# First attention: the values of two key tiles in one block of 256 columns

**Profiler page.** One profiled execution on the slowest core, in us unless ns is written; L12 is line 12 of the kernel. 1 busy time (PEld: TensorE's weight loads), 2 busy tenths in 40 slices (PEclk: granted clock), 3 DMA queues, 4 the chain that ended last, 5 costly groups with the idle time before them and its releaser, 6 DMA issues.

```text
span 914.3 us, 16239 instructions
## 1 busy us (share of the span) xinstructions
PE 875.8 (96%) x6172; PEld 400.6 (44%) x6172; DVE 633.6 (69%) x1100; ACT 585.8 (64%) x1014; POOL 127.8 (14%) x184
## 2 busy tenths in 40 slices
PE   5799999999999999899999999999999999999997
PEld 2122222232222223688888853333334633333396
DVE  5999999989999992475575576555554555555543
ACT  4069998889999999522233357666775267766722
POOL 0023024403000012022323301001100010000000
PEclk8579999999999999999999999999999999999999
DMA  2301111001101002011113626404500143000001
GB/s 58 41 2 29 15 25 20 3 2 25 20 2 37 2 2 96 1 35 50 39 53 61 101 38 85 50 3 66 74 0 7 30 60 45 1 1 1 1 1 47
DMA packets 33436, 28.06 MB, mean 31 GB/s; under 512 B 3856, under 2 KB 32976, under 8 KB 33360
## 3 DMA queue, kind: packets, MB, share of 16 engines
q1 hardware_dynamic: 29400, 23.42, 14.4%
q10 hardware_dynamic: 3960, 3.61, 2.6%
HBM read 9.52 MB, written 1.05 MB: 12 GB/s over the span
## 4 chain that ended last, share of the span: by engine, by line
PE 52%; ACT 2%; DVE 2%; issue 1%; DMA 1%; ACTq 0%; DVEq 0%
PE bank L1364 15%; PE pair L1092 9%; PE pair L1346 8%; PE bank L1104 6%; PE bank L1316 4%; PE bank L1373 4%; PE bank L1412 3%; PE bank L213 2%; PE pair L1630 1%; PE bank L1644 1%; ACT probs L1442 1%; DMA first_arena<-parts 1%; ACT work L1457 0%; PE bank L319 0%; PE bank L139 0%
## 5 line engine op out<-in xcount | busy, mean ns | idle before, releaser
L823 DVE TENSOR_REDUCE tops<-pair 128x1 f32<-128x1024 f32 x256 | 295.8, 1218 | 17.5 <-PE pair L518 14.5
L719 ACT ACTIVATE probs<-bank 128x512 f32<-128x512 f32 x512 | 274.9, 596 | 27.8 <-PE bank L541 23.9
L1442 ACT ACTIVATE probs<-pair 128x1024 f32<-128x1024 f32 x192 | 151.0, 812 | 73.6 <-PE pair L1346 73.2
L550 PE MATMUL bank<-probs,v_op 128*32 128x256 f32 x2048 | 164.2, 393 | 5.5 <-ACT work L732 5.1
L1364 PE MATMUL bank<-probs,v_sb 128*64 128x512 f32 (+3 forms) x768 | 165.5, 511 | 0.0
L518 PE MATMUL pair<-k_op,first_arena 56*128 56x512 bf16 x480 | 148.8, 392 | 3.6 <-DVE tops L823 1.6
L541 PE MATMUL bank<-first_arena,k_op 59*128 59x512 bf16 x480 | 147.9, 382 | 0.0
L1136 ACT ACTIVATE work<-pair 128x512 f32<-128x512 f32 x64 | 37.9, 598 | 99.1 <-PE pair L1092 95.8
L1530 DVE TENSOR_SCALAR probs<-probs 128x1024 f32<-128x1024 f32 (+3 forms) x160 | 84.7, 529 | 23.8 <-ACT probs L1442 23.0
L1092 PE MATMUL pair<-x_parts,w_parts 128*128 128x512 f32 x384 | 98.9, 406 | 1.1 <-DVE work L1171 1.1
L1525 DVE SCALAR_TENSOR_TENSOR probs<-probs,tri 128x256 f32<-128x256 f32 x128 | 54.7, 428 | 62.7 <-ACT probs L1442 61.0
(11 more groups left out here) (155 smaller groups left out, 810.8 us busy)
## 6 DMA issues: line engine op xcount, KB each, us to landing
second_arena<-parts SPq DMA_DIRECT2D x48, 128.0 KB, 4.2
first_arena<-parts SPq DMA_DIRECT2D x49, 64.0 KB
first_arena<-parts ACTq DMA_DIRECT2D x24, 128.0 KB, 4.6
first_arena<-parts SPq DMA_DIRECT2D x24, 128.0 KB, 4.4
w_up<-gate_w SPq DMA_DIRECT2D x16, 128.0 KB, 2.4
w_up<-up_w SPq DMA_DIRECT2D x16, 128.0 KB, 2.5
w_down<-down_w SPq DMA_DIRECT2D x16, 128.0 KB, 2.7
x<-x_in SPq DMA_DIRECT2D x4, 256.0 KB, 3.6
```

The source lines that it names most:

```text
L550: mm = nc.tensor.matmul(banks[2][32 * h:32 * h + 32, cols], v_op[:, tile, :], probs[:, 2 * (kt % 2) + h // 2, h % 2, cols], start=(kt == 0 ...
L719: nc.scalar.activation(probs[:, 2 * (kt % 2) + h // 2, h % 2, :], bank[:, :], ACT.Exp, scale=SCALE0 / COPIES0).then_inc(s_exp, 1)
L823: nc.vector.tensor_reduce(tops[:, u, t, h:h + 1], pair_banks[turn % 2][:, :, :], axis=AX.XY, op=ALU.max).then_inc(s_red, 1)
L1442: nc.scalar.activation(probs[:, i % 4, :, q0:CH], pair_banks[i % 2][:, :, q0:CH], ACT.Square, bias=1.0, scale=0.25).then_inc(s_square, 1)
```

**Old kernel.**

| what | value |
|---|---|
| median of 3 runs | 918.02 us (916.15 to 921.96) |
| profiled execution | 916.03 us, span 914.3 us |
| TensorE (PE) busy | 875.8 us, 96% |
| VectorE (DVE) busy | 633.6 us, 69% |
| ScalarE (ACT) busy | 585.8 us, 64% |
| stretch 200 to 300 us | PE 98.22, DVE 96.31, ACT 92.22 us busy, clock 1.00 |
| scores L541, x480 | 147.9 us |
| maxima L518, x480 | 148.8 us |
| values L550, x2048 | 164.2 us |
| exponentials L719, x512 | 274.9 us, 596 ns each |
| reductions L823, x256 | 295.8 us, 1218 ns each |

**Computes.**

```python
def _L0_attn_ref(x, Wq, Wk, Wv):          # x is layer-normed, (2, 1024, 128)
    q = (x @ Wq.T).reshape(B, S, 16, 8).transpose(0, 2, 1, 3)
    k = x @ Wk.T                          # (2, 1024, 8)
    v = x @ Wv.T
    dist = jnp.einsum('bhqd,bkd->bhqk', q, k) * scale
    dist = jax.nn.softmax(dist, axis=-1)
    att = jnp.einsum('bhqk,bkd->bhqd', dist, v)
    return att.transpose(0, 2, 1, 3).reshape(B, S, DIM_V)
...
x = x + _L0_attn_ref(_layernorm(x), Wq, Wk, Wv)
x = x + mixture of 8 experts, top 2
x = x + second attention (16 heads, Taylor features)
x = x + dense feed-forward
```

**Modification.** The values of key tiles 2j and 2j+1 form one block on half of the queries' columns. The block of the left half is issued in the even step 2j+2, that of the right half in the odd step 2j+3; each stands where the first value block of a step stood, and the second place is empty. A second buffer of the size of `probs` keeps the exponentials of four key tiles, and the waits count pairs of key tiles.

```diff
+    more_probs = sb("more_probs", [P, 4, 2, CH])
...
+    PAIRS_OF_TILES = KT // 2
...
+    def weight(kt, h):
+
+        return (probs, more_probs)[kt % 4 // 2][:, 2 * (kt % 2) + h // 2, h % 2, :]
...
-        def values(u, kt, half):
-
-            pe.wait_ge(s_exp, u * EXPS + HG * (kt + 1))
-            tile = (u // (UNITS // 2)) * KT + kt
+        def values(u, j, half):
+
+            pe.wait_ge(s_exp, u * EXPS + HG * 2 * (j + 1))
             cols = slice(HALF_CH * half, HALF_CH * (half + 1))
-            for h in range(HG):
-                mm = nc.tensor.matmul(banks[2][32 * h:32 * h + 32, cols], v_op[:, tile, :],
-                                      probs[:, 2 * (kt % 2) + h // 2, h % 2, cols],
-                                      start=(kt == 0 and half == 0), stop=(kt == KT - 1 and half == 1))
+            for kt in (2 * j, 2 * j + 1):
+                tile = (u // (UNITS // 2)) * KT + kt
+                for h in range(HG):
+                    mm = nc.tensor.matmul(banks[2][32 * h:32 * h + 32, cols], v_op[:, tile, :], weight(kt, h)[:, cols],
+                                          start=(kt == 0 and half == 0), stop=(kt == KT - 1 and half == 1))
             if half:
                 mm.then_inc(s_pv, 1)
...
-            def part_of_values(kt, half):
-                if kt:
-                    if kt == 1 and u and half == 0:
+            def part_of_values(kt):
+
+                if kt >= 2:
+                    if kt == 2 and u:
                         pe.wait_ge(s_pvcopy, u)
-                    values(u, kt - 1, half)
+                    values(u, kt // 2 - 1, kt % 2)
                 elif u:
-                    values(u - 1, KT - 1, half)
+                    values(u - 1, PAIRS_OF_TILES - 1, kt)
...
                 part_of_maximum(kt, 1)
-                part_of_values(kt, 0)
+                part_of_values(kt)
                 scores(u, kt, 2)
                 part_of_maximum(kt, 2)
                 scores(u, kt, 3)
                 part_of_maximum(kt, 3)
-                part_of_values(kt, 1)
...
-                if h == 0 and not (u == 0 and kt < 2):
-                    act.wait_ge(s_pv, u * KT + kt - 1)
+                if h == 0 and kt % 2 == 0 and not (u == 0 and kt < 4):
+                    act.wait_ge(s_pv, u * PAIRS_OF_TILES + kt // 2 - 1)
...
-                if kt == 0 and u:
+                if kt == 1 and u:
                     result(u - 1)
```

More of the change, by code:

```diff
@@ L663, in tensor @@
         for half in range(2):
-            values(UNITS - 1, KT - 1, half)
+            values(UNITS - 1, PAIRS_OF_TILES - 1, half)
         outputs(UNITS - 1)
@@ L715, in exponentials @@
                 act.wait_ge(s_sc, u * EXPS + HG * kt + h + 1)
-                if h == 0 and not (u == 0 and kt < 2):
-                    act.wait_ge(s_pv, u * KT + kt - 1)
+                if h == 0 and kt % 2 == 0 and not (u == 0 and kt < 4):
+                    act.wait_ge(s_pv, u * PAIRS_OF_TILES + kt // 2 - 1)
                 bank = ring_bank("score", EXPS * u + HG * kt + h)
-                nc.scalar.activation(probs[:, 2 * (kt % 2) + h // 2, h % 2, :], bank[:, :], ACT.Exp,
+                nc.scalar.activation(weight(kt, h), bank[:, :], ACT.Exp,
                                      scale=SCALE0 / COPIES0).then_inc(s_exp, 1)
@@ L728, in result @@
         def result(u):
-            act.wait_ge(s_pv, KT * (u + 1))
+            act.wait_ge(s_pv, PAIRS_OF_TILES * (u + 1))
             if u:
```

**After the run.** Slower: a run takes 3.7% more time than it did.

The kernel takes 951.59 us (950.95 to 955.27) against 918.13 us for the kernel before in the same comparison: the ratio is 1.0367, with a 95% interval of 1.0324 to 1.0411. That is 33 us slower. The profiled execution's span went from 914.3 to 949.2 us. The mean granted clock was 0.978 before and 0.977 after, so the clock is not the cause.

What follows compares the result with a forecast made beforehand. VectorE was taken to bind at 19.3 us a unit, saving at most 0.6 of 19.9 us, about 8 us over 14 units. Less up to 0.4 us a unit, 2 to 8 us remained: 912 us, between 904 and 921.

Steps and rivals of the forecast that it cites:

- The doubled block takes 1.0 to 1.07 us instead of twice 0.57: First attention, TensorE's values: a further round adds only about 0.22 to 0.25 us to a block, so one doubled block is shorter.
- TensorE gains about 0.2 us a key tile: First attention: one of two turns between scores and values in each key tile goes, giving TensorE 1.6 us a unit.
- VectorE, at 19.3 us a unit, then binds: First attention: VectorE keeps 16 reductions of 1.17 us plus about 0.6 us, so at most 0.6 of 19.9 us is gained.
- The doubled block holds back the next two scores, about 0.1 us per two key tiles: First attention, even key tiles: block awaits the last exponential, then delays scores 1 us; costs 0.4 us a unit at worst.
- Slower if ScalarE starves by 0.35 us at every even key tile, then about 930 us: First attention: starvation passes to the maxima, costing 0.8 us a unit; chance of slower by over 1%: 0.13.
- ScalarE's exponentials come every 0.55 us, so that it is almost level with the other engines: First attention, steady stretch: ScalarE needs 2.2 us a key tile, against TensorE's 2.21 and VectorE's 2.33.

**Why the prediction was wrong.**

The prediction was 912 us, between 904 and 921; the kernel took 951.6. The main cause of the loss is that the double block keeps TensorE from making scores for 1.01 us, and three PSUM banks of scores do not bridge that for ScalarE. Block, next score, its exponential, the score that waits for its bank, and the next block close a loop of 1.01 + 0.42 + 0.65 + 0.32 = 2.40 us, in every second step 2.56 us, since there the block also waits for the last exponential of the key tile before. A key tile took 2.21 us before. 8 key tiles times 0.27 us are 2.2 of the 2.5 us by which a unit of the attention in the later half grew (19.33 to 21.83 us); the rest lies in the steps that also make transposes or copy the accumulator. Runs show both halves of that cause. With the double block parted into its two key tiles again, and the second buffer kept, the kernel took 918.9 us, 1.0018 times the kernel before (0.9994 to 1.0041). With the double block moved behind the fourth score of a step and half of each maximum left out, a fourth bank of scores, and nothing else, took the time from 926.7 to 872.9 us.

Point by point:

- *The doubled block takes 1.0 to 1.07 us instead of twice 0.57.* Right: 1.01 us. The Trainium skill, "PSUM — Partial Sum Buffer", section "Engine vs sequencer instructions", says that matmuls start and complete in program order. The trace agrees: no score starts between 252.27 us, where a block begins, and 253.28 us.
- *TensorE gains about 0.2 us a key tile.* Right as a saving of TensorE's own work, about 0.25 us where the rest allowed it: with four banks and half of each maximum left out, double blocks behind the fourth score came every 1.96 us and pairs of short ones every 2.21, and the kernels took 872.9 and 908.0 us. In the change itself it was spent on waiting.
- *VectorE, at 19.3 us a unit, then binds.* This step failed. It compared the engines' sums of work and took the largest, but in the changed kernel no engine was the limit: a chain that runs through TensorE and ScalarE was. VectorE's wait for maxima rose from 14.5 to 36.2 us. That was an effect, not the cause: behind the last maximum, which is reduced from 372.1 us, the value blocks of the changed kernel kept their 2.56 and 2.39 us. And with the double block moved behind the fourth score of a step, leaving out half of each maximum left a unit at 20.29 us against 20.32.
- *The doubled block holds back the next two scores, about 0.1 us per two key tiles.* This term of the sum failed too. The mechanism was named and its size was missed. Measured were 0.50 us of idle ScalarE in the even step and 0.33 us in the odd one, and 4.96 us for two key tiles against the 4.67 us of VectorE's four reductions: 0.29 us, three times the term. The prediction named the three banks, but tied the loss to the even step's wait for an exponential; the loop through the ring of banks acts in every step. With the double block moved behind the fourth score, where that wait is absent, the undisturbed steps all took 2.40 us and the kernel 936.2 us: the larger part of the loss, some 19 of 33 us (1.0210 times the kernel before), stayed.
- *Slower if ScalarE starves by 0.35 us at every even key tile, then about 930 us.* This was the side on which it fell, and further: the even step lost 0.50 us of ScalarE's time and not 0.35, and the odd step, for which the prediction had nothing, 0.33. Slower by over 1% had a chance of 0.13. The rows of the kernel before allow an estimate of the loop: a block of 1.0 to 1.07 us, 0.42 us from a score to its exponential where ScalarE was idle (202.79 and 203.21 us), 0.60 us for the exponential, and 0.31 us from the last score to the block are 2.33 to 2.40 us, more than the 2.21 us of a step.
- *ScalarE's exponentials come every 0.55 us, so that it is almost level with the other engines.* The reading is right and the conclusion wrong. The 0.55 us are TensorE's pace, half of 1.11 us. When scores are always ready, as with the fourth bank, an exponential comes every 0.48 to 0.49 us. ScalarE had slack, and still starved.

What stays open is a version with a fourth score bank and whole maxima: no run tried it, and in the runs with four banks the fourth was taken from the maxima. The 872.9 us leave out half of each maximum, and so are not a time that this kernel could have as it stands. About 8 us of such runs' gain over the kernel before is the shorter run of maxima ahead of the first unit (their first reader started at 31.0 us instead of 39.1).

**What to carry to other kernels.**

When a change makes one stretch of an in-order engine longer without adding work, do not add up each engine's work. Walk the loop: start and end of the long block, first product readable, consumer, buffer free, next block; and compare that sum with the step's time. Here it was 2.40 against 2.21 us. Merging blocks and adding a buffer to the ring that feeds the other engine belong together: the merge cost 33 us with three banks. With four, and half of each maximum left out, it was worth 35 us where the block stood behind the fourth score, so that its operands were long ready (872.9 against 908.0 us), and nothing that can be told from noise where the change has it (906.7 us).

**What was not expected of the hardware.**

An exponential of 128x512 has a row of about 0.60 us, and the profile showed ten of them in 5.51 us without a gap, with ScalarE busy for 92.2 of 100 us. It still had slack of a tenth: with four banks of scores four took 1.91 us, 0.48 us each. Rows of consecutive instructions overlap by about 0.12 us, so that a delay shorter than the overlap shows as no idle time. The Trainium skill, "Perfetto Trace Analysis", section "Optimizing Scalar/DVE Operations", gives ScalarE a data-access overhead of about 51 ns an instruction on PSUM, which counts about twice in the profiled latency, as its second half overlaps with the next instruction. The Trainium skill, "ScalarE: Activation LUTs", section "Step-by-step: what each stage is for", gives 0.833 ns an element. An estimate from these two pages is 512 times 0.833 + 51 = 478 ns, and the trace agrees with its 0.48 us; the overlap of the rows, 0.12 us, is more than 51 ns.

VectorE's reductions also overlap: in a row they come every 1.17 us, while one alone has 1.22 us. When they were starved in groups of four, their busy time rose from 295.8 to 304.9 us for the same work.
